# A routing table cut to its row numbers, with the gates applied in the final combining

## The diff under test

The second table keeps its two row-number codes only, so that a product has 2 x 23 = 46 columns in place of 5 x 23 = 115, and the tile is laid out so that these 46 lie side by side for each pair (before, neighbours were 16 elements apart). VectorE builds the codes in one instruction instead of five. The results are scattered right after VectorE's bias addition. At the end the gates are applied: ScalarE multiplies the second rows, VectorE multiplies the first rows and adds the shared part, then adds the two. GpSimd no longer splits the gates into three bf16 parts.

```diff
-    CODES = 5
+    CODES = 2
...
-        block_code = sb("block_code", [P, CODES, BLOCKS, PAIRS], BF16)
+        block_code = sb("block_code", [P, PAIRS, CODES, BLOCKS], BF16)
...
-                        last = nc.tensor.matmul(ps_block_table, at_place[:, q, :, j % 4], block_code[:, :, :, j],
+                        last = nc.tensor.matmul(ps_block_table, at_place[:, q, :, j % 4], block_code[:, j, :, :],
                                                 start=(j == 0), stop=(j == PAIRS - 1))
...
-            def gated(j):
-                act.wait_ge(y_biased, j + 1)
-                nc.scalar.activation(y_sb[:, j, :], y_sb[:, j, :], ACT.Copy, scale=block_gate[:, 1, j:j + 1]).then_inc(y_ready, 1)
...
-            act.wait_ge(block_gate_ready, 1)
             for s in range(2, BLOCKS):
                 if s + 1 < TILES:
                     token_transposed(s + 1)
                 gelu(s)
-                gated(s - 2)
-            gated(BLOCKS - 2)
-            gated(BLOCKS - 1)
...
+            act.wait_ge(gates_ready, 1)
+            for q, batches in enumerate(QUARTERS):
+                act.wait_ge(y_in[q], 16 * K)
+                for b in batches:
+                    last = nc.scalar.activation(y_sum[:, b, :], y_pairs[:, 1, b, :], ACT.Copy, scale=gates[:, B + b:B + b + 1])
+                last.then_inc(y_sum_ready, 1)
...
-            dve.wait_ge(codes_ready, 1)
-            for i in range(CODES):
-                nc.vector.tensor_tensor(block_code[:, i, :, :], at_block[:, :, :], per_block(pair_codes[:, i, :]), ALU.mult)
+            nc.vector.tensor_tensor(block_code[:, :, :, :], at_block[:, :, :].rearrange("p j (i t) -> p j i t", i=1).to_broadcast([P, PAIRS, CODES, BLOCKS]),
+                                    pair_codes[:, :, :].rearrange("p (t i) j -> p j i t", t=1).to_broadcast([P, PAIRS, CODES, BLOCKS]), ALU.mult)
...
-                chain(nc.vector.tensor_tensor(block_gate[:, 0, :], block_table[:, 2, :], block_table[:, 3, :], ALU.add))
-                nc.vector.tensor_tensor(block_gate[:, 1, :], block_gate[:, 0, :], block_table[:, 4, :], ALU.add).then_inc(block_gate_ready, 1)
...
-                nc.vector.tensor_tensor(y_sb[:, j, :], ps_y[j % 2], bias_rows[:, bass.ds(o, D)], ALU.add).then_inc(y_biased, 1)
+                nc.vector.tensor_tensor(y_sb[:, j, :], ps_y[j % 2], bias_rows[:, bass.ds(o, D)], ALU.add).then_inc(y_ready, 1)
...
             for q, batches in enumerate(QUARTERS):
                 dve.wait_ge(y_in[q], 16 * K)
-                nc.vector.tensor_tensor(some(y_sum, batches), some(y_pairs[:, 0], batches), some(y_pairs[:, 1], batches),
-                                        ALU.add).then_inc(y_sum_ready, 1)
+                dve.wait_ge(base_ready, HALVES)
+                for b in batches:
+                    last = nc.vector.scalar_tensor_tensor(res[:, b, :], y_pairs[:, 0, b, :], gates[:, b:b + 1], base[:, b, :],
+                                                          ALU.mult, ALU.add)
+                chain(last)
                 dve.wait_ge(y_sum_ready, q + 1)
-                dve.wait_ge(base_ready, HALVES)
-                nc.vector.tensor_tensor(some(res, batches), some(y_sum, batches), some(base, batches), ALU.add).then_inc(res_ready, 1)
+                nc.vector.tensor_tensor(some(res, batches), some(res, batches), some(y_sum, batches), ALU.add).then_inc(res_ready, 1)
```

More of the change, by code:

```diff
@@ L120, in flamingo_gated_moe @@
         minus_rows = sb("minus_rows", [P, P, 4], F16)
-        block_starts = sb("block_starts", [P, BLOCKS, PAIRS], F16)
-        tile_starts = block_starts[:, 0:TILES, :]
+        block_starts = sb("block_starts", [P, BLOCKS], F16)
+        tile_starts = sb("tile_starts", [P, TILES, PAIRS], F16)
         token_codes = sb("token_codes", [P, PAIRS], F16)
@@ L125, in flamingo_gated_moe @@
         gates = sb("gates", [P, PAIRS])
-        gate_rest = sb("gate_rest", [P, 2, PAIRS])
         block_start = sb("block_start", [P, 1])
@@ L150, in flamingo_gated_moe @@
         at_place = sb("at_place", [P, PAIRS // 4, P, 4], BF16)
-        at_block = sb("at_block", [P, BLOCKS, PAIRS], BF16)
-        block_code = sb("block_code", [P, CODES, BLOCKS, PAIRS], BF16)
+        at_block = sb("at_block", [P, PAIRS, BLOCKS], BF16)
+        block_code = sb("block_code", [P, PAIRS, CODES, BLOCKS], BF16)
         block_table = sb("block_table", [P, CODES, BLOCKS])
-        block_gate = sb("block_gate", [P, 2, BLOCKS])
         block_row = sb("block_row", [P, BLOCKS], I32)
@@ L226, in flamingo_gated_moe @@
         logits_ps, top_ready, tanh_ready, gates_ready = sem("logits_ps"), sem("top_ready"), sem("tanh_ready"), sem("gates_ready")
-        half_g_ready, codes_ready, warm_in = sem("half_g_ready"), sem("codes_ready"), sem("warm_in")
+        half_g_ready, warm_in = sem("half_g_ready"), sem("warm_in")
         bias_rows_ps, bias_rows_ready = sem("bias_rows_ps"), sem("bias_rows_ready")
-        at_place_ready, block_table_ps, block_row_ready, block_gate_ready = (
-            sem("at_place_ready"), sem("block_table_ps"), sem("block_row_ready"), sem("block_gate_ready"))
+        at_place_ready, block_table_ps, block_row_ready = sem("at_place_ready"), sem("block_table_ps"), sem("block_row_ready")
         chosen_ready, rank_ps, at_row_ready, table_ps = sem("chosen_ready"), sem("rank_ps"), sem("at_row_ready"), sem("table_ps")
@@ L236, in flamingo_gated_moe @@
         f_ps, h_pre_ready, h_ready = sem("f_ps"), sem("h_pre_ready"), sem("h_ready")
-        y_ps, y_biased = sem("y_ps"), sem("y_biased")
+        y_ps = sem("y_ps")
         y_ready, y_sum_ready, res_ready = sem("y_ready"), sem("y_sum_ready"), sem("res_ready")
@@ L472, in second_product @@
                 pe.wait_ge(h_ready, j + 1)
-                at_least(pe, y_biased, j - 1)
+                at_least(pe, y_ready, j - 1)
                 if j == 1:
@@ L777, in _ @@
             nc.vector.tensor_scalar(begin[:, :], minus_begin[:, :], -1.0, None, ALU.mult).then_inc(offsets_ready, 1)
-            def per_block(t):
-                return t.rearrange("p (a j) -> p a j", a=1).to_broadcast([P, BLOCKS, PAIRS])
             chain(nc.vector.tensor_tensor(slot_of[:, :, :], ps_rank[:, 0:B * E].rearrange("p (b e) -> p b e", e=E),
@@ L790, in _ @@
             chain(nc.vector.scalar_tensor_tensor(minus_row[:, :], slot_up[:, :], TO_BLOCK, slot[:, :], ALU.subtract, ALU.subtract))
-            chain(nc.vector.tensor_tensor(at_block[:, :, :], block_starts[:, :, :], per_block(slot_tile[:, :]), ALU.is_equal))
-            dve.wait_ge(codes_ready, 1)
-            for i in range(CODES):
-                nc.vector.tensor_tensor(block_code[:, i, :, :], at_block[:, :, :], per_block(pair_codes[:, i, :]), ALU.mult)
+            chain(nc.vector.tensor_tensor(at_block[:, :, :], block_starts[:, :].rearrange("p (j t) -> p j t", j=1).to_broadcast([P, PAIRS, BLOCKS]),
+                                          slot_tile[:, :].rearrange("p (j t) -> p j t", t=1).to_broadcast([P, PAIRS, BLOCKS]), ALU.is_equal))
+            nc.vector.tensor_tensor(block_code[:, :, :, :], at_block[:, :, :].rearrange("p j (i t) -> p j i t", i=1).to_broadcast([P, PAIRS, CODES, BLOCKS]),
+                                    pair_codes[:, :, :].rearrange("p (t i) j -> p j i t", t=1).to_broadcast([P, PAIRS, CODES, BLOCKS]), ALU.mult)
             for q in range(PAIRS // 4):
@@ L848, in _ @@
             shared_base(1)
+            dve.wait_ge(gates_ready, 1)
             for q, batches in enumerate(QUARTERS):
                 dve.wait_ge(y_in[q], 16 * K)
-                nc.vector.tensor_tensor(some(y_sum, batches), some(y_pairs[:, 0], batches), some(y_pairs[:, 1], batches),
-                                        ALU.add).then_inc(y_sum_ready, 1)
+                dve.wait_ge(base_ready, HALVES)
[3 more added lines that the diff above has]
+                chain(last)
                 dve.wait_ge(y_sum_ready, q + 1)
-                dve.wait_ge(base_ready, HALVES)
-                nc.vector.tensor_tensor(some(res, batches), some(y_sum, batches), some(base, batches), ALU.add).then_inc(res_ready, 1)
+                nc.vector.tensor_tensor(some(res, batches), some(res, batches), some(y_sum, batches), ALU.add).then_inc(res_ready, 1)
         @block.gpsimd
@@ L881, in _ @@
             nc.gpsimd.iota(minus_rows[:, :, :], pattern=[[-1, P], [0, 4]], base=0, channel_multiplier=0, allow_small_or_imprecise_dtypes=True)
-            nc.gpsimd.iota(block_starts[:, :, :], pattern=[[P, BLOCKS], [0, PAIRS]], base=0, channel_multiplier=0,
+            nc.gpsimd.iota(block_starts[:, :], pattern=[[P, BLOCKS]], base=0, channel_multiplier=0, allow_small_or_imprecise_dtypes=True)
+            nc.gpsimd.iota(tile_starts[:, :, :], pattern=[[P, TILES], [0, PAIRS]], base=0, channel_multiplier=0,
                            allow_small_or_imprecise_dtypes=True)
@@ L909, in _ @@
```

(1 more changed line is left out.)

## What the kernel has to compute

```python
def moe(x):                                  # 1024 tokens x 128
    shared = new_gelu(x @ Wfc_s + bfc_s) @ Wproj_s + bproj_s
    topk_p, topk_i = jax.lax.top_k(softmax(x @ Wr), 2)
    topk_p = topk_p / topk_p.sum(-1, keepdims=True)
    gate = jnp.zeros((N, 8)).at[arange(N)[:, None], topk_i].add(topk_p)
    for e in range(8):
        routed += (new_gelu(x @ Wfc[e] + bfc[e]) @ Wproj[e] + bproj[e]) * gate[:, e:e+1]
    return shared + routed
x = x + tanh(g_xattn) * attention(layernorm(x), ctx, ctx, masks)
out = x + tanh(g_ffn) * moe(layernorm(x))
```

## Where the time went without the edit

| | |
|---|---|
| time, median of 3 runs (lowest to highest) | 104.56 us (104.21 to 105.12) |
| the profiled execution: its time, its span | 105.5 us, 103.6 us |
| PE busy; DVE; ACT; POOL | 86%; 54%; 46%; 49% |
| chain that ended last, by engine | PE 66%, DMA 11%, DVE 11%, ACT 4%, issue 3% |
| first products L465, second products L477 | 21 to 25 us each, 184 instructions each |
| gate multiplication on ScalarE, L590 | 23 times, mean 396 ns |
| multiply-add of VectorE on 128x128, L665 | 8 times, mean 346 ns |

### Its profile

The page is one execution under the profiler, slowest core; times in us unless marked ns, Lnnn a source line. Parts: engine busy times, 40 slices in busy tenths (PEclk is TensorE's granted clock), DMA queues, the critical chain, the costliest instruction groups (busy, mean ns, idle before and its releaser), DMA issues.

```text
span 103.6 us, 2379 instructions
## 1 busy us (share of the span) xinstructions
PE 88.6 (86%) x673; PEld 79.0 (76%) x673; DVE 56.3 (54%) x208; ACT 48.0 (46%) x113; POOL 50.9 (49%) x84
## 2 busy tenths in 40 slices
PE   3998897799986998799999999999999999968000
PEld 3996695598632985558999999999999999767000
DVE  0296542985879994222347865464364646301391
ACT  0524727787358006350475766767636363530000
POOL 6847000242017678777777766546437463670000
PEclk9999999999999999996699999999999999999955
DMA  1936000002300169999999998999881101000873
GB/s 34 289 95 202 0 6 0 0 3 101 101 0 0 32 234 274 296 356 394 386 379 386 383 385 305 295 354 305 299 298 45 52 25 49 0 7 0 263 232 112
DMA packets 9678, 18.08 MB, mean 174 GB/s; under 512 B 1567, under 2 KB 5922, under 8 KB 9666
## 3 DMA queue, kind: packets, MB, share of 16 engines
q1 hardware_dynamic: 6752, 14.71, 41.8%
q0 software_dynamic: 1280, 2.17, 6.2%
q10 hardware_dynamic: 1634, 1.05, 3.4%
HBM read 15.83 MB, written 2.56 MB: 177 GB/s over the span
## 4 chain that ended last, share of the span: by engine, by line
PE 66%; DMA 11%; DVE 11%; ACT 4%; issue 3%; POOL 2%; POOLq 1%; ACTq 0%; DVEq 0%
PE bank L477 21%; PE bank L465 20%; PE bank L303 8%; DMA xg<-x2n_scratch,token_row 5%; DMA y_pairs<-y_scratch 3%; PE bank L448 3%; PE bank L298 3%; DMA y_scratch<-y_sb,block_row 2%; PE bank L324 2%; PE bank L440 2%; PE bank L335 2%; PE bank L400 2%; DVE top_idx L693 1%; ACT probsT L509 1%; DVE at_row L758 1%
## 5 line engine op out<-in xcount | busy, mean ns | idle before, releaser
L924 POOL DMA_INDIRECT y_scratch<-y_sb,block_row x23 | 22.6, 983 | 15.7 <-ACT y_sb L590 12.9
L465 PE MATMUL bank<-xgT,w 128*128 x184 | 25.1, 281 | 0.0
L477 PE MATMUL bank<-w,h 128*128 128x128 f32 x184 | 24.8, 281 | 0.0
L465 PEld LDWEIGHTS bank<-xgT,w 128*128 128x128 f32 x184 | 23.3, 198 | 1.1 <-issue 1.0
L825 DVE TENSOR_TENSOR h_pre<-bank,small 128x512 f32<-128x512 f32 x23 | 15.9, 692 | 14.8 <-PE bank L465 14.2
L477 PEld LDWEIGHTS bank<-w,h 128*128 128x128 f32 x184 | 23.1, 198 | 0.0
L586 ACT ACTIVATE h<-h_pre 128x512 f32<-128x512 f32 x23 | 14.5, 630 | 12.4 <-DVE h_pre L825 12.4
L918 POOL DMA_INDIRECT xg<-x2n_scratch,token_row x16 | 15.3, 956 | 5.4 <-issue 4.3
L303 PE MATMUL bank<-ident 128*128 128x128 f32 x66 | 11.0, 327 | 1.6 <-POOL ident L867 1.6
L303 PEld LDWEIGHTS bank<-ident 128*128 128x128 f32 x66 | 10.2, 238 | 1.6 <-POOL ident L867 1.6
L832 DVE TENSOR_TENSOR y_sb<-bank,bias_rows 128x128 f32<-128x128 f32 x23 | 6.7, 292 | 7.7 <-PE bank L477 7.5
(11 more groups left out here) (141 smaller groups left out, 103.5 us busy)
## 6 DMA issues: line engine op xcount, KB each, us to landing
w<-in_w_all SPq DMA_DIRECT2D x23, 512.0 KB, 5.9
ctx_sb<-in_ctx_in ACTq DMA_DIRECT2D x2, 256.0 KB, 4.5
x_sb<-in_x SPq DMA_DIRECT2D x2, 256.0 KB, 4.3
shared_w<-in_w_all SPq DMA_DIRECT2D x1, 512.0 KB, 3.3
y_pairs<-y_scratch SPq DMA_DIRECT2D x4, 128.0 KB, 2.9
y_pairs<-y_scratch ACTq DMA_DIRECT2D x4, 128.0 KB, 3.5
out<-res SPq DMA_DIRECT2D x4, 128.0 KB, 1.8
y_scratch<-y_sb,block_row POOLq DMA_INDIRECT x23
```

The source lines that it names most:

```text
L465: last = nc.tensor.matmul(ps_f[j % 2][:, c * P:(c + 1) * P], w[:, j % WEIGHTS, c * P:(c + 1) * P], xgT[:, bass.ds(first[j], P)], start=Tru ...
L477: last = nc.tensor.matmul(ps_y[j % 2], h[:, j % 3, c * P:(c + 1) * P], w[:, j % WEIGHTS, HID + c * D:HID + (c + 1) * D], start=(c == 0), s ...
L924: nc.gpsimd.indirect_dma_start(out=y_dram[:, :], out_offset=bass.IndirectOffsetOnAxis(ap=block_row[:, j:j + 1].bitcast(U32), axis=0), in_= ...
```

## Forecast, written ahead of the run

The prediction took TensorE as the bound from 44 to 90 us and summed 104.6 - 2.0 (table) - 1.6 (clock) - 0.4 (scatter) + 0.6 (combining) = 101.2 us, 102.8 us without the clock's part; range 100.2 to 103.0 us.

## Measured

The kernel now needs 3.1% less time.

| | before | after |
|---|---|---|
| median (lowest to highest), 4 runs each | 104.84 us (104.21 to 105.29) | 102.55 us (101.42 to 103.52) |
| ratio | | 0.9687, 95% interval 0.959 to 0.9784 |
| profiled execution: span, mean granted clock | 103.6 us, 0.96 | 99.9 us, 0.978 |

The account below looks back on a forecast made before the run.

Parts of the forecast that it names:

- The table's sixteen products: Second table on TensorE: sixteen products on the chain of waits go from 3.35 us to 1.4 us, 2.0 us saved.
- The price of 0.09 us each: Expected time per second-table product with 46 columns side by side, after the first table's 0.08 us with 16 columns.
- The clock behind the table: TensorE right behind the second table: granted clock, 0.51 for 3.3 us, likelier than not stays up, returning 1.6 us.
- The last scatter comes 0.4 us sooner: Before the last scatters: ScalarE's 0.40 us gate multiplication goes, about 0.4 us saved.
- The combining costs 0.6 us more: At the end: VectorE's multiply-adds and waits cost 0.1 us more per quarter and 0.2 us once, 0.6 us lost.
- The building of the codes gives nothing: Code building on VectorE, ahead of the second table: ends long before TensorE arrives, so it gives nothing.
- The way to no gain, DMA as the next limit: Weight loads and gathers, 38 to 60 us: TensorE waits for block 2's and 3's data, clock falls, about 104.8 us.

## Looking back

### Why the prediction was right in its range, and where its sum was off

The prediction was 101.2 us, from 100.2 to 103.0 us, and the measured median is 102.55 us. **The main cause is the second table's product.** With the short table alone, and the gates handled as before, the kernel took 101.17 us against 105.45 us; with the gates moved to the end alone it took 106.80 us. The gain has two parts: block 2 begins 1.9 us sooner, and TensorE's clock falls less often, which is worth some 2 us where it happens (the changed kernel's executions stand at 101.5 and at 103.5 us).

- *The table's sixteen products were on the chain of waits and would take 1.4 us in place of 3.35 us, 2.0 us saved.* On the path: yes. The size was off: they take 0.69 us. The price of 0.09 us each was taken from eight products of the first table in 0.65 us, and that is not TensorE's own pace: they run four at a time, and each four waits for VectorE's next `at_row`, of which four take 1.46 us. The rows stand below. The surplus was worth nothing, since TensorE then waited 0.76 us for block 2's weights. From the table's start to block 2 it went from 3.34 to 1.44 us: 1.9 us saved, near the forecast for a partly different reason.
- *What made them slow.* It was the stride of the moving operand, the one whose columns are streamed (`block_code`). 115 columns that lie 16 bf16 elements apart took 3.51 us, 115 side by side 1.02 us, 46 apart 1.54 us, 46 side by side 0.69 us; the strided weights (`at_place`) were the same in all four. From 46 to 115 columns that is (3.51 - 1.54) / 16 / 69 = 1.8 ns for each further column apart, and 0.3 ns side by side. By the Trainium skill, SBUF — State Buffer, in the section on Door 1, the DMA port swizzle, reads reach full bandwidth only with at least two hits in each 16-byte line; the trace agrees, as neighbours 32 bytes apart never share a line. Each half of the change is enough to bring TensorE to block 2 by 44.5 us, after 47.5 us before: the kernel took 101.55 us with 46 columns apart and 102.75 us with 115 side by side, the second too near to before for its few executions to show a gain.
- *The clock behind the table would stay up, 1.6 us returned.* The mechanism was right: from block 2's first product to the last bias addition the profile gained 1.55 us, and with 2.7 us of thin strided products put behind the new table the granted clock was 0.50 (1.2 GHz) again. With 2.7 us of full-size products there it stayed at 1.00 (2.4 GHz), and the medians are 104.42 and 102.81 us, 1.6 us apart. **What the sum left out is that the clock falls in some executions and not in others.** The kernel before keeps a mean clock of 0.969 or more in five of twenty executions (103.0 to 103.7 us), the changed one of 0.973 or more in two of four (101.4 and 101.6 us); the other two are at 103.5 us. The sum of 101.2 us describes the better executions within 0.3 us, and the median of 102.55 us lies between the pairs, so that it came out inside the range is in part luck. In the Trainium skill, TensorE: Matmul & The Clock Gate, the section on oscillation in real kernels tells of the clock falling in waits for data; here it fell while TensorE had work without a gap, of the thin kind.
- *The last scatter comes 0.4 us sooner.* Measured: from the last bias addition to the last scatter 1.83 us after 2.29 us, 0.46 us gained. The landing then took 0.39 us longer in this profile, and ate it; over eight profiles of this case it took between 2.13 and 3.28 us, so one profile cannot tell more.
- *The combining costs 0.6 us more.* Measured: 4.23 us after 3.54 us, 0.69 us. Moving the gates therefore wins nothing by itself. At mean clocks of 0.971 to 0.976 and measured together, the short table with the old handling of the gates took 101.0 to 101.2 us, and the full change with its 46 columns left apart 101.2 to 101.6 us. What moving the gates bought was room in the table, and for TensorE's part that room was not needed once the columns lay side by side.
- *The building of the codes gives nothing.* True for TensorE, which arrives 4 us after it. But one long VectorE instruction in place of five lengthened a gather issued meanwhile from 0.94 to 1.39 us, and to 2.53 us with 115 columns.
- *The way to no gain, DMA as the next limit.* It came about for one block: 0.76 us of waiting for weights. It capped the gain and did not undo it, and the clock stayed up behind it in the profiled execution.

The rows behind the price of a product, from VectorE's and TensorE's timelines of the kernel before:

```profile
32.51 1.46 DVE L758 TENSOR_TENSOR at_row<-minus_rows,minus_row 128x512 f16<-128x512 f16 x4
...
33.01 0.32 PE L430 MATMUL bank<-tile_code,at_row 128*128 128x16 f16 x4 [0.88 <-DVE at_row L758]
33.34 0.31 PE L430 MATMUL bank<-tile_code,at_row 128*128 128x16 f16 x4
```

What stays open: where the clock fell in the two executions at 103.5 us, of which there is no trace. It need not be behind the table. A second place exists, 28 to 32 us in the routing, behind products of 8 columns each, where the profiles of two experiment kernels show 0.50, and it is outside of what the change touches. A count speaks for it: a mean clock of 0.949 or below, as in the two profiles with both falls, occurs in 11 of 43 executions with slow thin products at the table and in none of the 26 with a quick table. Then the fall behind the table would be gone in every execution, and what is left would be the one in the routing. That is argued and not shown.

### What to carry to other kernels

In one-hot table products on TensorE, look at the stride of the moving operand before cutting columns: sixteen products of 115 columns cost 3.5 us apart and 1.0 us side by side. A slow thin product costs twice, by its duration and by the clock for the full-size work behind it, so the windows after it belong in the sum, weighted by how often the fall is seen over several executions. Once such a stretch is short, read off when the next data lands: here 0.69 us was no better than 1.4 us. And before a row is used as a price, check that the engine did not wait within it.

### What the runs showed of the hardware that was not expected

- Beside one long VectorE instruction, a gather that GpSimd issues meanwhile takes longer. Its own span is 0.95 us; beside VectorE's product of two SBUF operands of 128x736 bf16 (0.92 us) it was 1.39 us, beside one of 128x1840 (2.08 us) it was 2.53 us, and beside five of 128x368 (1.45 us together) 0.94 us. With the longest, TensorE later waited 0.46 and 0.45 us for gathered tokens; the kernel before had a wait of 0.71 us for a gather without it, so what it cost is not shown. The Trainium skill, SBUF — State Buffer, § Who interferes with whom, infers that such a two-operand instruction does not hold up the writing of descriptors, but has it contend with a GpSimd instruction that reads SBUF. A gather takes its row numbers from SBUF, and no run here tells which of the two grew longer.
- The clock can fall although TensorE is never idle: it was at 0.50 behind 3.51 us of thin strided products, and again behind a table of 0.69 us with 2.7 us of such products after it. The fall is not in every execution of a kernel.

VectorE's five instructions and the gather beside them in the kernel before, then the one instruction and its gather in the changed kernel:

```profile
37.23 1.45 DVE L794 TENSOR_TENSOR block_code<-at_block,pair_codes 128x368 bf16<-128x368 bf16 x5
37.78 0.94 POOL L918 DMA_INDIRECT xg<-x2n_scratch,token_row  x1 [0.30 <-issue]
...
37.45 0.92 DVE L785 TENSOR_TENSOR block_code<-at_block,pair_codes 128x736 bf16<-128x736 bf16 x1
37.81 1.39 POOL L907 DMA_INDIRECT xg<-x2n_scratch,token_row  x1 [0.30 <-issue]
```
